# Layer 2 of a two-layer spectral/convolutional network, convolved on x1 itself, with h laid out by image on the partition halves

**Profile.** One profiled execution on the slowest core, in us unless ns is written; L12 is line 12 of the kernel. 1 busy time (PEld: TensorE's weight loads), 2 busy tenths in 40 slices (PEclk: granted clock), 3 DMA queues, 4 the chain that ended last, 5 costly groups with the idle time before them and its releaser, 6 DMA issues. The chain is left out here.

```text
span 1263.2 us, 12830 instructions; the slowest of 8 cores (1230.9 to 1263.2 us)
## 1 busy us (share of the span) xinstructions
PE 944.7 (75%) x4424; PEld 647.3 (51%) x4424; DVE 937.9 (74%) x1166; ACT 855.5 (68%) x994; POOL 722.4 (57%) x451
## 2 busy tenths in 40 slices
PE   3856042988888788888888885256888799969995
PEld 2534032666566566666666664122433344449995
DVE  2668935999999999999999998034667758953332
ACT  1657842777787778777877783124767678878784
POOL 0255638578778777877787773023434445528544
PEclk9866556799999999999999998668989999989998
DMA  6788893335455364526445330499999997636767
GB/s 187 233 249 281 282 315 92 71 92 158 125 155 138 103 195 122 165 87 191 125 122 163 112 104 34 143 211 234 220 225 234 233 200 175 146 142 226 218 222 260
DMA packets 128367, 220.76 MB, mean 175 GB/s; under 512 B 4996, under 2 KB 98206, under 8 KB 120350
## 3 DMA queue, kind: packets, MB, share of 16 engines
q1 hardware_dynamic: 128302, 219.94, 63.5%
HBM read 147.83 MB, written 72.09 MB: 174 GB/s over the span
## 5 line engine op out<-in xcount | busy, mean ns | idle before, releaser
L1080 PE MATMUL pC<-xn,tp 112*128 112x512 f32 x512 | 237.5, 620 | 34.9 <-DMA tp<-in_taps 33.4
L1286 POOL TENSOR_SCALAR xn<-xg,rstd_x,nmr_x 112x1024 f32<-112x1024 f32 (+1 forms) x128 | 121.3, 967 | 213.4 <-DMA xg<-x 95.8
L1080 PEld LDWEIGHTS pC<-xn,tp 112*128 112x128 f32 x512 | 98.5, 197 | 163.2 <-issue 114.7
L886 POOL TENSOR_TENSOR fa<-fi,stage 128x1024 f32<-128x1024 f32 x32 | 75.5, 2360 | 150.8 <-ACT fi L714 133.7
L618 PE MATMUL pZ<-first,xnT 128*128 128x256 f32 x512 | 138.4, 395 | 0.0
L726 ACT ACTIVATE ot<-pZ 128x1024 f32<-128x1024 f32 x32 | 62.8, 1962 | 108.9 <-PE pZ L633 98.9
L1415 POOL TENSOR_TENSOR x1t<-x1t,b_o 128x512 f32<-128x512 f32 x64 | 80.5, 1294 | 72.9 <-DMA x1t<-x1n 72.9
L1386 ACT ACTIVATE hT<-dT,bias_o,scale_o 64x512 f32<-64x512 f32 x128 | 100.2, 783 | 30.6 <-PE dT L1359 28.8
L618 PEld LDWEIGHTS pZ<-first,xnT 128*128 128x128 f32 x512 | 102.0, 199 | 24.2 <-issue 2.8
L652 PE MATMUL pZ<-av,kept 128*128 128x512 f32 x128 | 71.6, 642 | 52.5 <-ACT fi L714 45.4
L1132 ACT ACTIVATE zt<-pC 64x512 f32<-64x512 f32 x128 | 75.7, 592 | 45.5 <-PE pC L1080 43.2
(11 more groups left out here) (154 smaller groups left out, 2462.8 us busy)
## 6 DMA issues: line engine op xcount, KB each, us to landing
xg<-x SPq DMA_DIRECT2D x32, 896.0 KB, 11.3
stage<-in_x SPq DMA_DIRECT2D x8, 2048.0 KB, 10.9
stage<-in_x SPq DMA_DIRECT2D x16, 1024.0 KB, 7.1
stage<-btabs SPq DMA_DIRECT2D x64, 256.0 KB, 8.2
x<-ot SPq DMA_DIRECT2D x8, 2048.0 KB
x1t<-x1n SPq DMA_DIRECT2D x16, 1024.0 KB, 7.0
out_y<-x1t SPq DMA_DIRECT2D x16, 1024.0 KB, 9.0
xs<-x SPq DMA_DIRECT2D x29, 512.0 KB, 9.4
```

The costliest lines, as they stand in the source:

```text
L886: g.tensor_tensor(w2c(fa[par][:, :]), f, pair(tables[:, 0, :]), ALU.mult).then_inc(p_done, 1)
L1080: last = pe.matmul(pC[c % NPS][:, :], tp[g % NTP][:, cc, dist, :], xn[g % 2][:, cc, :, :, dist:dist + K], start=dist == 0, stop=dist == 1)
L1286: p.tensor_scalar(view(dst[:, 0, 0, b, to:to + 1], [B * (K + 1), BLK], [BLK * B * (K + 1), CG], [1, k1 - k0]), src[:, :, b, :, k0:k1], rst ...
```

**Old kernel.**

| quantity | value |
|---|---|
| time, median of 3 (lowest to highest) | 1254.52 us (1250.06 to 1255.08) |
| the profiled execution's own time, and its span | 1265.04 us, 1263.2 us |
| spans of the 8 cores | 1230.9 to 1263.2 us |
| mean granted clock of TensorE, the two dies | 0.907 and 0.916 |
| busy PE, DVE, ACT, POOL | 944.7, 937.9, 855.5, 722.4 us |
| last eviction of layer 1 ends; first product of layer 2's convolution | 799 us; 836.6 us |
| last step of the convolution on VectorE; first transpose of the output stage | 1123.0 us; 1123.3 us |
| one table load of ScalarE | 1283 ns |
| loads in layer 2 by the page: `xg`, `xs`; time to landing | 32 of 896 KB, 29 of 512 KB; 11.3 and 9.4 us |
| output stage: loads of x1n, stores of y | 16 and 16 of 1024 KB, 7.0 and 9.0 us |
| GpSimd's idleness for `x1t` in the output stage | 72.9 us |

**Task.**

```python
def _L1_conv_ref(x, A_kernel, B_kernel, gate_A_kernel, gate_B_kernel, W_out, b_out, T):   # T = 8
    # x: (B, 128, 128, 128 channels); *_f are FFTs of centred 7x7 kernels, one for each channel
    x_f = fft2(x)
    gate_A = sigmoid(ifft_real(gA_f * x_f))
    gate_B = sigmoid(ifft_real(gB_f * x_f))
    a_t = ifft_real(A_f) * gate_A            # not zero only near one corner of the image
    b_t = ifft_real(B_f * x_f) * gate_B
    # h = 0; T times: h = sigmoid(a_t) * ... + sigmoid(-a_t) * h, in log space, with values softplus(b_t) + EPS
    log_coeffs, log_values = -softplus(a_t), -softplus(-a_t) + log(softplus(b_t) + EPS)
    h_final = exp(associative_scan(log_coeffs, log_values)[-1])
    return h_final @ W_out + b_out

x = x + _L0_conv_ref(_gn(x), ...)            # gives x1
x = x + _L1_conv_ref(_gn(x), ...)            # _gn: mean and variance over (h, w, 4 channels), 32 groups
```

**Modification.** Layer 2 is rebuilt, and the output stage with it:

- x1 is written in blocks: for each group and each row offset within a block of 8, 17 blocks lie next to each other, with the first column repeated as a 17th (`K + 1`). `layer0` writes that column with one more activation in half of its units. The store of each column set is 10 DMAs instead of 3; the last one is split over groups 0-1, 2-7 and 8-31, the last part inside `layer1`.
- `layer1` loads each group once, in two DMAs into five buffers. TensorE convolves x1 as it is. The normalisation moves behind the product: mean and 1/sd go in as `shift` on VectorE and as bias and scale of the sigmoid on ScalarE, with 1/sd again as the scale of the softplus.
- The statistics are counted by VectorE from `xg` on 64 partitions, in four instructions a group; GpSimd does the small arithmetic for two groups at a time, TensorE sums over partitions, ScalarE takes the root.
- h lies by image: image 0 in partitions 0-63, image 1 in 64-127, all 128 channels along the free axis. Sigmoid and product are done for each channel and image. One table function, Softplus, replaces sigmoid, logarithm and minimum.
- The corner's 49 tap sums go from VectorE to GpSimd, in 17 instructions.
- `output` has 6 tiles instead of 4 and 4 PSUM buffers instead of 2 for each product, 4 transposes a step instead of 8, one eviction instead of two; SyncE's queue only loads, ScalarE's queue stores.

```diff
+def x1_store(eng, x1, ot, r, g0, g1, done):
+
+    def rows(h0, e, o, n, a, b):
+        src = ot[h0:h0 + n, a:b, :, :, :].rearrange("p g b c k -> p g (b c k)")
+        eng.dma_start(x1[a:b, o:o + n, r, e, :].rearrange("g o n -> o g n"), src).then_inc(done, 16)
+
+    if g1 - g0 <= 2:
+        rows(0, 0, EDGE, OH - EDGE, g0, g1)
+        rows(H - EDGE, BLK, 0, EDGE, g0, g1)
+        for g in range(g0, g1):
+            src = ot[OH - EDGE:H - EDGE, g, :, :, :].rearrange("p b c k -> p (b c k)")
+            eng.dma_start(x1[g, :, r, 1:BLK, :].rearrange("o e n -> e o n"), src).then_inc(done, 16)
+    else:
+        for o in range(OH):
+            h0, e = (o - EDGE, 0) if o >= EDGE else (o - EDGE + OH, 1)
+            src = view(ot[h0:H, g0, 0, 0, 0:1], [ROW, g1 - g0], [1, ROW])
+            src = bass.AP(src.tensor, src.offset, [[src.ap[0][0] * OH, BLK]] + [list(z) for z in src.ap[1:]])
+            eng.dma_start(x1[g0:g1, o, r, e:e + BLK, :].rearrange("g e n -> e g n"), src).then_inc(done, 16)
+    rows(H - EDGE, 0, 0, EDGE, g0, g1)
+    rows(0, BLK, EDGE, EDGE, g0, g1)
...
+                    if kt == 1 and r + 1 < R:
+                        x1_store(sp, x1, ot, r, 0, G, x1_out)
+                    if kt == 1 and r + 1 == R:
+                        x1_store(sp, x1, ot, r, 0, SPLIT[0], x1_in[0])
+                if u == 3:
+                    sp.dma_start(tp[:, :, :, :], taps[0]).then_inc(tp_in[0], 16)
...
+                if kt == 0:
+                    act.activation(view(ot[:, 0, b, 0, K:K + 1], [B * CG * (K + 1), G], [K + 1, CG]), pZ[:, 2, 0:C].rearrange("p (g c) -> p g c", c=CG),
+                                   ACT.Copy).then_inc(out_done, 1)
...
+        xg = [sb(f"xg{i}", [KIN, BLK, B, CG, K + 1]) for i in range(NXG)]
+        tp = [tp0] + [sb(f"tp{i}", [KIN, CG, 2, 2 * HR]) for i in range(1, NTP)]
...
+        counts = {0: ((2, 0), (2, 1)), 1: ((3, 0), (3, 1))}
+        for g in range(4, G):
+            for b in range(B):
+                counts.setdefault(2 * g - 5 + b, ())
+                counts[2 * g - 5 + b] += ((g, b),)
...
+                dst = xg[g % NXG][:, :, :, :, :].rearrange("p e b c k -> p (e b c k)")
+                sp.dma_start(dst[0:HR, :], x1[g, :, :, 0:BLK, :].rearrange("o r e n -> (o r) (e n)")).then_inc(xg_in[g % NXG], 16)
+                sp.dma_start(dst[HR:KIN, :], x1[g, 0:TAPS - 1, :, 1:BLK + 1, :].rearrange("o r e n -> (o r) (e n)")).then_inc(xg_in[g % NXG], 16)
...
+            sp.wait_ge(x1_in[0], n_store(0, SPLIT[0]))
             load_x(0)
+            sp.dma_start(late_t[:, :], late).then_inc(late_in, 16)
+            sp.dma_start(s["b_o"][:, :], dram(b_out, 0, [0, P], [1, C])).then_inc(late_in, 16)
+            sp.dma_start(tp[1][:, :, :, :], taps[1]).then_inc(tp_in[1], 16)
+            x1_store(sp, x1, ot, R - 1, SPLIT[1], G, x1_in[2])
+            for g in range(1, SPLIT[0]):
+                load_x(g)
+            sp.wait_ge(x1_in[1], n_store(SPLIT[0], SPLIT[1]))
+            for g in range(SPLIT[0], NXG):
+                load_x(g)
...
+                    src = view(xg[g % NXG][:, 0, 0, cc, dist:dist + 1], [CG * (K + 1), B], [ROW, BLK], [1, K])
+                    last = pe.matmul(pC[c % NPS][:, :], tp[g % NTP][:, cc, dist, :], src, start=dist == 0, stop=dist == 1)
...
+                n, at = divmod(c + 1, 2 * CG)
+                if c > 3 and at == 0 and n < NB:
+                    mean_of(n)
+                if c > 3 and at == 2 and 0 < n < NB:
+                    variance_of(n)
...
+            def softplus(g):
+                act.wait_ge(bt_done, B * CG * (g + 1))
+                act.wait_ge(g_st, gn(g // 2, "r1"))
+                z = flat(hs[:, CG * g:CG * (g + 1), :])
+                act.activation(z, z, ACT.Softplus, scale=rs[:, g:g + 1]).then_inc(sp_done, 1)
...
+            for q in range(C // 2):
+                if q % 4 == 0 and q and q // 4 < NB:
+                    mean_copy(q // 4)
+                if q in soft:
+                    for g in soft[q]:
+                        softplus(g)
+                if q % 4 == 0 and q:
+                    root(q // 4)
+                for c in (2 * q, 2 * q + 1):
+                    g = c // CG
+                    act.wait_ge(conv_done, c + 1)
+                    if c >= 2:
+                        act.wait_ge(bt_done, B * (c - 1))
+                    act.wait_ge(g_st, gn(g // 2, "bias"))
+                    act.wait_ge(r_done, g // 2 + 1)
+                    for b in range(B):
+                        act.activation(zt[c % 2][:, b * PIX // 2:(b + 1) * PIX // 2], pC[c % NPS][HR:P, b * PIX // 2:(b + 1) * PIX // 2], ACT.Sigmoid,
+                                       bias=bias[0:HR, g, b, c % CG:c % CG + 1], scale=rstd[0:HR, g, b:b + 1]).then_inc(z_done, 1)
...
+                for i in range(2):
+                    v.bn_stats(st[:, g, b, i, :], view(xg[g % NXG][0:HR, i * BLK // 2, b, 0, 0:1], [ROW, BLK // 2], [K + 1, CG], [1, K])).then_inc(counted, 1)
...
+                        cols = slice(b * PIX // 2, (b + 1) * PIX // 2)
+                        tsc(hs[b * HR:(b + 1) * HR, c, :], pC[c % NPS][0:HR, cols], shift[0:HR, g, b, c % CG:c % CG + 1],
+                            zt[c % 2][:, cols], ALU.add, ALU.mult).then_inc(bt_done, 1)
...
+            def sums(n):
+                g_.wait_ge(counted, counted_to(2 * n + 1))
+                if n:
+                    g_.wait_ge(mean_ps, n)
+                step("h1", tt(h1[:, :, :], fields(n, 1, [3, 2]), fields(n, 7, [3, 2]), ALU.add))
+                step("ms", tt(ms[:, :], h1[:, :, 0], h1[:, :, 1], ALU.add))
+            def squares(n):
+                g_.wait_ge(mean_sb, n + 1)
+                m = mean[:, 2 * n, 0:1]
+                step("shift", tt(shift[:, 2 * n:2 * n + 2, :, :].rearrange("p g b c -> p g b c"), view(m, [B, 2], [1, B], [0, CG]),
+                                 view(sumt[:, 0, 2 * n, 0:1], [CG, 2], [0, B], [1, CG]), ALU.mult))
+                step("dev", tt(dev[:, :, :], fields(n, 1, [3, 4]), view(mean[0:HR, 2 * n, 0:1], [1, 2 * B], [0, 4]), ALU.subtract))
+                step("sq", tt(dev[:, :, :], dev[:, :, :], dev[:, :, :], ALU.mult))
+                step("em", g_.tensor_scalar(em[:, :, :], fields(n, 2, [3, 4]), 1.0 / 256, None, ALU.mult))
+                step("d2", tt(dev[:, :, :], dev[:, :, :], em[:, :, :], ALU.add))
+                step("h2", tt(h2[:, :, :], dev[:, :, 0:2], dev[:, :, 2:4], ALU.add))
+                if n:
+                    g_.wait_ge(var_ps, n)
+                step("vs", tt(vs[:, :], h2[:, :, 0], h2[:, :, 1], ALU.add))
...
+                g_.wait_ge(r_done, n + 1)
+                gs = slice(2 * n, 2 * n + 2)
+                step("mr", tt(mr[:, gs, :], mean[:, gs, :], rstd[:, gs, :], ALU.mult))
+                step("bias", tt(bias[:, gs, :, :], view(mr[:, 2 * n, 0:1], [B, 2], [1, B], [0, CG]),
+                                view(sumt[:, 1, 2 * n, 0:1], [CG, 2], [0, B], [1, CG]), ALU.mult))
+                for b in range(B):
+                    step(f"r{b}", g_.tensor_scalar(rs[b * HR:(b + 1) * HR, gs], rstd[b * HR:(b + 1) * HR, gs, b], 1.0, None, ALU.mult))
...
+                for b in range(B):
+                    sp.dma_start(xt[t % NX][b * HR:(b + 1) * HR, :, :], x1n[b, rows(t)].rearrange("h r k c -> (h r) k c")).then_inc(x_in[t % NX], 16)
...
+                for k in range(KQ):
+                    last = pe.transpose(pT[n % ND][:, k, :], hs[:, :, t * K + st * KQ + k], s["ident"][:, :])
...
+            def store(t):
+                act.wait_ge(v_done, (t + 1) * STEPS)
+                for b in range(B):
+                    act.dma_start(y[b, rows(t)].rearrange("h r k c -> (h r) k c"), xt[t % NX][b * HR:(b + 1) * HR, :, :]).then_inc(y_out[t % NX], 16)
+
+            for n in range(NS):
+                if n % STEPS == 2 and n > STEPS:
+                    store(n // STEPS - 1)
...
+                act.activation(flat(hT[n % ND][:, :, :]), flat(pT[n % ND][:, :, :]), ACT.Identity,
+                               bias=s["bias_o"][:, :], scale=s["scale_o"][:, :]).then_inc(a_done, 1)
```

More of the change, by code:

```diff
@@ L563, in x_rows, with outs @@
             return xt[u // B % NXT][:, u % B, :, :]
+        def outs(u):
+            return 2 * u + sum(v // B % 2 == 0 for v in range(u))
         def n_stores(u):
@@ L901, in _, with layer1 @@
                 middle(u)
[L904 to L916, removed]
+    return ot, n_stores(UNITS)
+def layer1(nc, x1, x1n, taps, late, b_out, tp0, tp_in, hs, ot, x1_in, x1n_in, s):
+    NB = G // 2
+    HC = C - 22
     with ExitStack() as ctx:
@@ L932, in layer1 @@
[L932 to L941, removed]
@@ L942, in layer1 @@
-        cn = sb("cn", [C, CORNER, CORNER, B])
-        acc, c1, c2 = (sb(n, [C, TAPS, TAPS, B]) for n in ("acc", "c1", "c2"))
+        xg = [sb(f"xg{i}", [KIN, BLK, B, CG, K + 1]) for i in range(NXG)]
+        tp = [tp0] + [sb(f"tp{i}", [KIN, CG, 2, 2 * HR]) for i in range(1, NTP)]
+        late_t = sb("late", [P, sum(LATE.values())])
```

(52 more changed lines are left out.)

529 lines of the change are left out of this document (221 added, 308 removed).

**After the run.** Slower: a run takes 4.2% more time than it did.

The changed kernel takes 1306.4 us (median of 4, 1300.09 to 1310.0), the kernel before 1254.15 us beside it. The ratio is 1.0418, with a 95% interval of 1.0369 to 1.0467: the change costs about 52 us. The profiled execution took 1300.09 us, its slowest core's span is 1298.0 us.

A forecast was written before the change was run, and what follows sets the result against it. With taps in time, the chain of small steps between engines, once per two groups, was to bound layer 2's convolution; 31 + 4 + 5 + 20 - 2 = 58 us off 1254.5 gave 1196 us, range 1164 to 1228.

The forecast's parts named there:

- 15.3 us per two groups, 245 us: Layer 2's convolution: 11.8 us VectorE work plus 3.5 idle per two groups, sixteen times 15.3: 245 us for 276.
- TensorE alone would need 220: Layer 2's convolution: TensorE by itself would need 220 us, below the 245 forecast.
- Some nine dependent steps of GpSimd near 0.63 us: Layer 2's convolution: GpSimd puts these steps between the mean and the first sigmoid, per two groups, near 0.63 us each.
- ScalarE's block of 6.3 us: Layer 2's convolution: three table loads of 1.28 us, two softplus and a root, about 6.3 us per two groups.
- The taps should land in time: Layer 2's convolution: without the second copy of x1, late taps should no longer idle TensorE, 33.4 us before.
- about 2 us: Layer 1: the extra column of x1 was to cost about 2 us.
- 20 us less: Output stage: 33.5 MB at an assumed 280 GB/s take 120 us for 140, 20 us less.
- Start and end of layer 2: Layer 2: start 4 us less of 37; end, 11 us of logarithms and minima, becomes one softplus, 5 us less.
- The way to the other side: Whole kernel: loop 304 us, layer 1 25 us slower, output 20 us less: 1288 us; slower had chance 0.04.
- a statistics chain of 19 us: Layer 2's convolution, slower case: the chain stretches two groups to 19 us, 304 in all, 28 more than now.
- scattered stores: Layer 1, slower case: scattered stores of x1 delay it by 25 us.

**Why the prediction was wrong.**

The prediction said 1196 us, range 1164 to 1228, and gave "slower" 4 chances in 100; the kernel took 1306.4 us. The main cause of the outcome has two halves. In layer 2's convolution, which grew from 269.7 to 315.9 us, the matmul for the mean of the next two groups stands in TensorE's queue between the products; TensorE stands still there until VectorE has counted, and in most cases comes back at half clock. 34 of the 46 us came back when VectorE counted one group earlier and nothing else was changed. In layer 1, which grew from 554.7 to 584.0 us, the store of x1 in pieces of 544 bytes outlasts its slot: all 29 us came back with 512-byte pieces at a pitch of 512 bytes. The two were not mended together; by subtraction from 1306.4 that would give an estimate of 1242 us, still 46 above the forecast.

- **Layer 2's loop, "15.3 us per two groups, 245 us": the step that failed.** It took 19.7 us, 315.9 in all. The forecast had VectorE busy for 11.8 us and idle for 3.5. Its instructions took 13.0 us, since a product of half the length took 474 ns (0.4 forecast); it stood idle for 7.2 us, 65.8 us in all for ScalarE's root and 49.5 for sigmoids, over sixteen (successive instructions overlap a little, so the two don't add up to 19.7). "TensorE alone would need 220" was taken as a floor that would never bind. But TensorE's queue holds the matmul for the mean between its products, so that it waits for VectorE's counts (45.2 us, 15 times). Behind one such wait of 2.75 us the granted clock was 0.57 (1.00 later), 8 products took 6.46 us for 3.85, and the variance behind them came late; over all eight cores they took more than 5 us in 87 of 120 pairs of groups. Root, inverse, bias, a table load and the next sigmoid follow, then three quarters of the pair's work on VectorE, then the counts for which TensorE waits: a closed ring, longer than any engine's work. With the counts one group earlier alone the loop was 282.0 us and the kernel 1270.67. That is still 37 us above the forecast: in that run VectorE's 13.0 us of work (11.8 forecast) and 4.6 us of waiting for ScalarE (3.5 forecast) made up the 17.6 us of a pair, so both terms of the sum were too small even without the ring.
- **"Some nine dependent steps of GpSimd near 0.63 us".** They took 0.2 us each (0.19 to 0.26): three times too dear, and still not the limit. The price of a 112x64 instruction doesn't carry over to 64x4.
- **ScalarE's block of 6.3 us.** It is there as forecast, 6.5 us. Leaving the softplus out gave 16 us, and not the 50 that a block alone on the path would give, since the variance, late behind TensorE's slow products, ran beside it. Once the counts came earlier, this block was what VectorE waited for.
- **"The taps should land in time": right.** The DMA share fell from 0.95 to 0.60, and TensorE waited 0.5 us for taps, 33.4 before. The loads of the taps land in 5.3 us (last figure, median), 8.3 in the convolution of the kernel before:

```profile
tp<-in_taps SPq DMA_DIRECT2D x29, 448.0 KB, 5.3
```

- **Layer 1, "about 2 us" for the extra column: failed, +29.3 us.** The price was put on the wrong part of the change. The extra activation cost 5 us at most alone and nothing once the store was in time. What cost was the row length of the stored tensor, 136 numbers for 128. The store's ten DMAs instead of three did not: with three DMAs of the same 544-byte pieces layer 1 took 590.6 us. Before, the store let the next eviction go 14.7 us after its first issue where that had to wait; after, 16.8 us (means over eight cores). Unheld, the eviction comes 14.1 to 14.2 us after that issue, so there was no slack for two more. ScalarE's late eviction delays its gates, and TensorE waits for them longer. Core 0's waits in layer 1, in the kernel before:

```profile
PE pZ L652 <- ACT fi L714: 42.7, 29, 2.5
...
ACT ot L726 <- DMA x<-ot: 16.0, 6, 3.0
```

and in the changed kernel:

```profile
PE pZ L686 <- ACT fi L748: 71.6, 29, 4.0
...
ACT ot L761 <- DMA x<-ot: 33.9, 7, 5.2
```

Behind the longer wait TensorE is slow again. Its sums of one unit before (idle 1.42 us ahead):

```profile
318.11 1.12 PE L652 MATMUL pZ<-av,kept 128*128 128x512 f32 x2 [1.42 <-ACT fi L714]
319.07 0.59 PE L653 MATMUL pZ<-n,kept 128*128 128x256 f32 x2
319.50 0.59 PE L654 MATMUL pZ<-n,nident 128*128 128x256 f32 x2
319.94 1.02 PE L655 MATMUL pZ<-n,nident 128*128 128x512 f32 x2
```

and after (idle 3.94 us ahead):

```profile
318.92 1.28 PE L686 MATMUL pZ<-av,kept 128*128 128x512 f32 x2 [3.94 <-ACT fi L748]
319.99 1.06 PE L687 MATMUL pZ<-n,kept 128*128 128x256 f32 x2
320.84 1.06 PE L688 MATMUL pZ<-n,nident 128*128 128x256 f32 x2
321.69 1.76 PE L689 MATMUL pZ<-n,nident 128*128 128x512 f32 x2
```

The same four lines take 2.9 us and 4.5 us. Units of 17.9 us became 20.8 and 19.4 in two of four. With pieces of 512 bytes at a pitch of 512 layer 1 took 555.4 us, as before; with the same pieces at a pitch of 544, 586.5. So where the pieces start is enough to cost the time. Their length is enough too: in the run with three DMAs of 544-byte pieces, those of the first column set all started at a multiple of 256 bytes, and that set still took 16.7 us, where the same set in pieces of 512 bytes took 14.5 at the same starts. The Trainium skill says in "DMA: Bandwidth & Descriptors", section "How a descriptor splits into AXI transactions", that a transaction starts at a 256-byte boundary, and that the bytes ahead of the descriptor's start are paid for; the pair of runs agrees with it for writes to DRAM (31 us). At 544 bytes apart, seven of eight pieces start off such a boundary. By the same section's rule a piece of 544 bytes on a boundary and one of 512 off it both need three transactions where a piece of 512 on it needs two; the first set's 16.7 and 14.5 us agree with that.
- **Output stage, "20 us less": right in kind, too small.** It gained 29 us from first to last transpose. The term that was mis-sized is the rate: 280 GB/s was assumed, 301 was moved, and the stage stands at a DMA share of 0.96 (0.70 before). That DMA is its limit now was not tested. ScalarE's single eviction took 785 ns, 650 forecast, and had room for it.
- **Start and end of layer 2, "4 us" and "5 us" less.** The start became 2.5 us longer: the load of the second group stands in SyncE's queue behind the store of groups 8 to 31, and VectorE waited 12.85 us for it on the slowest core. No run moved it. The end became 3.8 us shorter.
- **The way to the other side was named and held for unlikely.** It had the loop at 304 us by a statistics chain of 19 us, layer 1 at 25 us more by scattered stores, the output stage at 20 less: 1288 us. The runs showed 316, 29 and 29. The chain was right in kind, though it was TensorE's queue that closed it; the scatter of the stores was not the cause, the pieces' length and starts were. The fault was to give 4% to two chains that had been reckoned on engines' busy times alone.

**What to carry to other kernels.**

A matmul on small data, for a statistic, that stands between products in TensorE's queue binds TensorE to whoever makes that data: ask how many products TensorE is ahead at that point, and put the producer's work ahead by that much, without moving the matmul along. A standstill can also cost part of the clock of the products behind it, so idle time of an engine that has plenty of room is not free. When a padding changes the pitch of a tensor in DRAM, reckon the store anew even if it grows by 6% only: either the 32 bytes more or the shifted starts took this kernel's layer 1 from 555 to some 587 us, in a stage whose buffer was just free in time.

**What the runs showed of the hardware.**

- 4096 pieces of 512 bytes (and two small halos) released the waiting eviction 14.5 to 14.7 us after the first issue where every piece started at a multiple of 256 bytes, and about 16.7 us where the pieces did not. Pieces of 544 bytes took 16.7 us at either start. By the trace's packets a piece took 27 ns in the first case (median) and 33 to 36 ns in the others.
- TensorE's granted clock was 0.57 in the 6.4 us behind an idle time of 2.75 us, and 0.62 in the 3.6 us behind one of 3.9 us; behind 1.42 us of idleness it was 1.00. The same idle time of 2.75 us was followed by fast products in other pairs.
- Halving an instruction's length didn't halve its time: on VectorE 685 to 474 ns, with an addition in the same instruction, and on ScalarE 592 to 559 ns, with a bias and a scale read for each partition. How much of it the added operands cost was not measured.
- An elementwise GpSimd step on 64x4 to 128x16 numbers took 0.19 to 0.26 us, where one on 112x64 had taken 0.63 us.
- A table load of ScalarE took 1.28 us, and the activation behind it started at once. The Trainium skill's page "ScalarE: Activation LUTs", section "What ACT_TABLE_LOAD costs", gives 1283 ns for the load and 1380 more for draining; the first agrees with the traces, and the second doesn't show in them: the mean's copy ends at 978.15 us and the load starts at 978.17.
